# Splitting the deep layers' weights during the expert stage, with other edits and a new order of steps in the deep stage

### What is the reference?

```python
x = _layernorm(x + linear_attention(x))            # 4 heads of 32
x = _layernorm(x + experts(x))                     # 8 experts, top 2, and a shared one; hidden 128
x = _layernorm(x + feature_attention(x))           # 16 heads, causal, learned feature maps
x = _layernorm(x + deep(x))
# deep:
for i in range(6):
    x = attn_layer(shift_tokens(x), Wqkv[i], q_scale[i], k_scale[i], Wo[i]) + x   # 16 heads of 64, window 32
    x = ffn_layer(shift_tokens(x), ln_g[i], ln_b[i], W1[i], b1[i], W2[i], b2[i]) + x   # hidden 341, gated GELU
# attn_layer:
q = l2norm(q) * qs;  k = l2norm(k) * ksc
q = q * cos * scale + rotate_half(q) * sin * scale
k = k * cos * inv + rotate_half(k) * sin * inv
# ffn_layer:
xn = (x - mu) / jnp.sqrt(var + 1e-05) * g + bln
a, gate = jnp.split(xn @ W1 + b1, 2, -1)
return a * gelu(gate) @ W2 + b2
```

### What does the change do?

The linear stage's end loads the experts' weights and the two operands that the feature stage folds. The expert stage does that fold at its start, loads the feature stage's other weights, multiplies the rotary tables by the q and k scales for all six layers on POOL, and in its second loop streams the deep stage's Wqkv and W1 of all layers through SBUF in 16 units of 1408 columns: ACT rounds (two units per turn of the loop), POOL subtracts, and both parts go to DRAM. Its end puts layer 0's Wqkv parts in SBUF. In the deep stage POOL's DMA queue brings each later layer's parts straight to their place at steps 22 to 47, counted from the last pair but one of the layer, and the tables come in by DMA. Each sine part is one operation in place of two halves. The copy of X to the transposed tile is a DMA. The normalisation of the feed-forward block goes from DVE to ACT, with the negated product of mean and inverse deviation as its bias. b2 is a 86th row of the last tile of W2 against a row of ones. Most of the steps get new numbers.

```diff
@@ -183,6 +188,9 @@
             sp.dma_start(beta[:], w["beta"].rearrange("a b d -> d (a b)")).then_inc(loaded, 16)
             sp.dma_start(bout[:], w["b_out"].rearrange("(o d) -> o d", o=1).to_broadcast([P, D])).then_inc(loaded, 16)
             sp.dma_start(bd[:], c["heads32"]).then_inc(loaded, 16)
+            for to, source in ahead:
+                sp.dma_start(to, source).then_inc(ahead_in, 16)
+            sp.wait_ge(ahead_in, 16 * len(ahead))
         LOADED = 96
...
-def expert_stage(nc, X, c, w):
-    NE = 8
...
+def expert_weights(nc, ctx, c, w, w_next):
+    def sb(name, shape):
+        return ctx.enter_context(nc.sbuf_tensor(name, shape, F32))
+    w13 = sb("e_w13", [P, NE + 1, 2, P])
+    w2 = sb("e_w2", [P, NE + 1, D])
+    gw = sb("e_gw", [P, NE])
+    bias = sb("e_bias", [P, NE])
+    rank = sb("e_rank", [P, NE])
+    wT = sb("e_wT", [P, 2, PAIRS, D])
+    kern = sb("e_kern", [P, 2, PAIRS, HD])
+    loads = [(gw[:], w["gate_w"]), (bias[:], w["expert_bias"].rearrange("(o d) -> o d", o=1).to_broadcast([P, NE])),
+             (rank[:], c["rank8"]), (w13[:, 0:NE, 0], w["w1"]), (w13[:, 0:NE, 1], w["w3"]), (w2[:, 0:NE], w["w2"]),
+             (w13[:, NE, 0], w["sw1"]), (w13[:, NE, 1], w["sw3"]), (w2[:, NE], w["sw2"]),
+             (wT[:, 0], w_next["WqT"].rearrange("(r p) d -> p r d", p=P)),
+             (wT[:, 1], w_next["WkT"].rearrange("(r p) d -> p r d", p=P)),
+             (kern[:, 0], w_next["Kq"].rearrange("(r h) d f -> (h d) r f", h=2)),
+             (kern[:, 1], w_next["Kk"].rearrange("(r h) d f -> (h d) r f", h=2))]
+    return (w13, w2, gw, bias, rank, wT, kern), loads
...
+            def load(u, j):
+                sp.dma_start(plain[:, j], source[:, bass.ds(UNIT * u, UNIT)]).then_inc(plain_in[j], 16)
+            sp.dma_start(rope[:], c["rope"]).then_inc(scales_in, 16)
...
+            for j in range(2):
+                load(j, j)
+            for to, at in ahead:
+                sp.dma_start(to, at).then_inc(ahead_in, 16)
+            sp.wait_ge(roped, count(4 * DEPTH))
+            sp.dma_start(split["table"].rearrange("l p q e k d -> p l (q e k d)"),
+                         ropes[:].rearrange("p l q e k d -> p l (q e k d)")).then_inc(ropes_out, 16)
+            with sp.Fori(0, NI - 1) as i:
+                for j in range(2):
+                    sp.wait_ge(split_low, count(2 * i + j + 1))
+                    sp.wait_ge(scales_in, 48)
+                    load(2 * i + j + 2, j)
+            for j in range(2):
+                sp.wait_ge(high_out[j], 16 * NI)
+                sp.wait_ge(low_out[j], 16 * NI)
...
+            def rotary(l, part):
+                by = qks[:, part, l]
+                pool.tensor_tensor(ropes[:, l, part, 0], rope[:, part, 0], by[:, None].to_broadcast([P, 2, HD]),
+                                   ALU.mult).then_inc(roped, 1)
+                turned = by.rearrange("p (a d) -> p a d", a=2)[:, ::-1][:, None].to_broadcast([P, 2, 2, 32])
+                pool.tensor_tensor(ropes[:, l, part, 1].rearrange("p k (a d) -> p k a d", a=2),
+                                   rope[:, part, 1].rearrange("p k (a d) -> p k a d", a=2), turned,
+                                   ALU.mult).then_inc(roped, 1)
+            def low_unit(i, j):
+                u = 2 * i + j
+                pool.wait_ge(split_high, count(u + 1))
+                if not (isinstance(u, int) and u == 0):
+                    pool.wait_ge(high_out[1 - j], 16 * (i + j))
+                if not (isinstance(u, int) and u < 2):
+                    pool.wait_ge(low_out[j], 16 * i)
+                pool.tensor_tensor(low[:, j], plain[:, j], high[:, j].bitcast(F32), ALU.subtract).then_inc(split_low, 1)
+                pool.wait_ge(split_low, count(u + 1))
+                pool.dma_start(split["hi"][:, bass.ds(UNIT * u, UNIT)], high[:, j]).then_inc(high_out[j], 16)
+                pool.dma_start(split["lo"][:, bass.ds(UNIT * u, UNIT)], low[:, j]).then_inc(low_out[j], 16)
+            pool.wait_ge(scales_in, 48)
+            for l in range(DEPTH):
+                for part in range(2):
+                    rotary(l, part)
+            with pool.Fori(0, NI) as i:
+                stage(i)
+            stage(NI)
+            for j in range(2):
+                low_unit(0, j)
+            with pool.Fori(1, NI - 1) as i:
+                stage(NI + i)
+                for j in range(2):
+                    low_unit(i, j)
+            stage(2 * NI - 1)
+            for j in range(2):
+                pool.wait_ge(high_out[j], 16 * NI - 16)
+                pool.wait_ge(low_out[j], 16 * NI - 16)
+            pool.dma_start(wqkv_hi[:], split["hi"][:, 0:3 * INNER]).then_inc(first_in, 16)
+            pool.dma_start(wqkv_lo[:], split["lo"][:, 0:3 * INNER]).then_inc(first_in, 16)
+            for j in range(2):
+                low_unit(NI - 1, j)
         @block.tensor
...
-            pe.wait_ge(loaded, LOADED)
+            for j in range(4):
+                part, a = divmod(j, 2)
+                if j >= 2:
+                    pe.wait_ge(fold_kept, j - 1)
+                for r in range(PAIRS):
+                    t = pe.matmul(hb[1 + a][:, r * HD:(r + 1) * HD], wT[64 * a:64 * a + 64, part, r],
+                                  kern[64 * a:64 * a + 64, part, r], start=True, stop=True)
+                t.then_inc(folded, 1)
             with pe.Fori(0, NI) as i:
                 turn_x(i)
...
+            def split_unit(u, j):
+                act.wait_ge(plain_in[j], 8 * (u - j) + 16)
+                act.wait_ge(split_low, count(u))
+                act.activation(high[:, j], plain[:, j], ACT.Copy).then_inc(split_high, 1)
             act.preload_act_table(ACT.Silu)
             with act.Fori(0, NI) as i:
...
+                        split_unit(2 * i + j, j)
                     if s < UN:
                         u = UN * i + s
                         k, e = divmod(s, NE + 1)
...
-def feature_stage(nc, X, c, w):
+def feature_weights(nc, ctx, c, w):
+    def sb(name, shape):
+        return ctx.enter_context(nc.sbuf_tensor(name, shape, F32))
+    wf = sb("g_wf", [P, 3 * INNER])
+    wo = sb("g_wo", [P, PAIRS, D])
+    tri = sb("g_tri", [P, 3 * P])
+    loads = [(wf[:, 2 * INNER:3 * INNER], w["Wv"]), (wo[:], w["Wo"].rearrange("(r p) n -> p r n", p=P)), (tri[:], c["causal"])]
+    return (wf, wo, tri), loads
...
-PROJ_STEPS = (-15, -14, -13, -12, -11, -10, -8, -7, -6, 5, 12, 13, 15)
+PROJ_STEPS = (-15, -14, -13, -12, -11, -10, -9, -8, -5, 7, 11, 12, 15)
 TURN_ORDER = [(0, 0, 0), (0, 1, 0), (1, 0, 0), (1, 1, 0), (0, 0, 1), (0, 1, 1), (1, 0, 1), (1, 1, 1)]
-TURN_STEPS = (3, 4, 5, 9, 10, 11, 12, 13)
+TURN_STEPS = (4, 6, 7, 8, 9, 13, 14, 15)
 TURNED_FOR = (4, 8)
 STEPS = 16
-STAGE_STEP = -16
-SINE_STEPS = (-6, -1, 0, 9)
-REDUCE_STEPS = (-12, -9, -7, -5)
-COSINE_STEPS = (-6, -3, 2, 6)
-NEWTON_STEP = -1
-SCALE_STEPS = (3, 6, 9, 12)
-TABLE_STEP = 6
-SCORE_STEPS = (0, 6)
-HIGHEST_STEPS = (4, 9)
-EXP_STEPS = (4, 11)
-TOTAL_STEPS = (7, 11)
-NORM_STEPS = (16, 18)
-FLIP_STEPS = (12, 18)
-MIX_STEPS = (14, 20)
-DRAIN_STEPS = (17, 22)
-OUT_STEPS = (27, 28)
-ADD_ATTN_STEP = 29
+SINE_STEPS = (-10, -9, -4, 3)
+REDUCE_STEPS = (-9, -8, -7, -3)
+COSINE_STEPS = (-5, -4, 2, 7)
+NEWTON_STEP = -2
+SCALE_STEPS = (-2, 1, 3, 5)
+SCORE_STEPS = (0, 5)
+HIGHEST_STEPS = (4, 10)
+EXP_STEPS = (5, 12)
+TOTAL_STEPS = (9, 15)
+NORM_STEPS = (8, 16)
+FLIP_STEPS = (11, 18)
+MIX_STEPS = (13, 21)
+DRAIN_STEPS = (15, 22)
+OUT_STEPS = (25, 26)
+ADD_ATTN_STEP = 28
 B_STAT_STEP = 0
-B_POWER_STEP = 5
-B_BIAS_STEP = 11
-B_NORMAL_STEP = 5
-B_TURN_STEP = 7
-B_AFFINE_STEP = 8
-B_LOW_STEP = 11
-B_HIDDEN_STEPS = (13, 18, 25)
-B_GELU_STEPS = (14, 19, 25)
-B_GATED_STEPS = (15, 20, 26)
+B_POWER_STEP = 1
+B_AWAY_STEP = 7
+B_NORMAL_STEP = 8
+B_TURN_STEP = 13
+B_AFFINE_STEP = 13
+B_LOW_STEP = 14
+B_HIDDEN_STEPS = (17, 20, 24)
+B_GELU_STEPS = (17, 20, 24)
+B_GATED_STEPS = (17, 23, 27)
 B_OUT_STEP = 28
-B_ADD_STEP = 30
-CHUNK_STEPS = (0, 3, STEPS)
-LOW_STEPS = (0, 3, STEPS + 2)
+B_ADD_STEP = 31
+CHUNK_STEPS = (22, 23, 24, 29, 45, 47)
 ROWS = 16
...
         @block.sync
         def _(sp):
             for s in counters:
                 sp.sem_inc(s, 1)
-            sp.dma_start(rope[:], c["rope"]).then_inc(const_in, 16)
             sp.dma_start(mask32, c["mask"][:, 0:P]).then_inc(const_in, 16)
-            sp.dma_start(wqkv, w["Wqkv"][0]).then_inc(wqkv_in, 16)
             sp.dma_start(kept, X[:].rearrange("p b d -> p (b d)")).then_inc(x_kept, 16)
...
-            def load_chunk(l, k):
-                if k < 2:
-                    sp.wait_ge(w1_low, count(l))
-                else:
-                    sp.wait_ge(wqkv_low, count(CHUNKS * l + k - 1))
-                sp.wait_ge(const_in, 32)
-                at = k * 512
-                sp.dma_start(w_ring[:, k % 2], w["Wqkv"][bass.ds(l, 1), :, at:at + 512].rearrange("o d n -> (o d) n"))\
-                    .then_inc(ring_in[k % 2], 16)
-            def load_w1(l):
+            def load_table(l, j):
```

(161 more changed lines are left out.)

210 lines of the change are left out of this document (77 added, 133 removed).

### Where does the old version spend its time?

How to read it: one execution, slowest core, us unless ns; L and a number is a source line. 1 busy time by engine, 2 the same in 40 slices (tenths; PEclk the granted TensorE clock), 3 DMA queues, 4 the chain that set the end, 5 groups by cost and what they waited for, 6 DMA issues and landing times. The chain is left out here.

```text
span 5129.9 us, 175146 instructions
## 1 busy us (share of the span) xinstructions
PE 4355.0 (85%) x70208; PEld 3374.6 (66%) x70208; DVE 4164.4 (81%) x6496; ACT 3012.5 (59%) x5346; POOL 2948.1 (57%) x1813
## 2 busy tenths in 40 slices
PE   5796899999489888888888887988889889888895
PEld 3564677788267666667666666766666666666674
DVE  5343899997798879889888888989889889888884
ACT  3463333332366667677667666767667667666662
POOL 0001666664576657666666666666666666666661
PEclk9797899999799989999899999999999999999997
DMA  0000000000132322222232222232223232223222
GB/s 20 14 0 22 1 0 0 0 0 1 57 71 53 66 61 60 64 62 53 59 75 60 54 65 60 58 75 53 54 59 73 58 67 54 61 60 66 51 63 59
DMA packets 208041, 241.89 MB, mean 47 GB/s; under 512 B 86286, under 2 KB 109836, under 8 KB 206988
## 3 DMA queue, kind: packets, MB, share of 16 engines
q1 hardware_dynamic: 207372, 231.73, 20.0%
HBM read 26.12 MB, written 4.19 MB: 6 GB/s over the span
## 5 line engine op out<-in xcount | busy, mean ns | idle before, releaser
L2053 POOL TENSOR_TENSOR raw<-raw,rs 128x1024 f32<-128x1024 f32 x384 | 749.8, 1959 | 916.6 <-DVE rs L1868 468.5
L2043 POOL TENSOR_TENSOR spare<-raw,table 128x512 f32<-128x512 f32 x768 | 1023.9, 1361 | 134.4 <-DVE raw L1847 107.9
L1465 PE MATMUL shared<-wqkv_lo,xT_hi 128*128 128x512 f32 x1152 | 569.3, 494 | 151.4 <-DVE xT_lo L1877 80.5
L1840 DVE TENSOR_TENSOR raw<-raw,table 128x1024 f32<-128x1024 f32 x384 | 679.6, 1770 | 13.0 <-POOL spare L2043 7.1
L1689 ACT ACTIVATE raw<-shared 128x512 f32<-128x512 f32 x768 | 463.8, 604 | 239.4 <-PE shared L1467 229.2
L1847 DVE TENSOR_TENSOR raw<-raw,spare 128x1024 f32<-128x1024 f32 x384 | 588.0, 1531 | 13.2
L1520 PE MATMUL trn<-ident,raw 128*128 128x128 f32 x3072 | 494.5, 285 | 106.5 <-POOL raw L2053 75.1
L1520 PEld LDWEIGHTS trn<-ident,raw 128*128 128x128 f32 x3072 | 359.7, 144 | 303.8 <-POOL raw L2053 88.6
L1834 DVE TENSOR_REDUCE ss<-spare 128x16 f32<-128x1024 f32 x384 | 455.1, 1185 | 17.5 <-ACT spare L1694 17.5
L1466 PE MATMUL shared<-wqkv_hi,xT_lo 128*128 128x512 f32 x1152 | 463.6, 402 | 5.1 <-issue 5.0
L1694 ACT ACTIVATE spare<-shared 128x512 f32<-128x512 f32 x768 | 463.9, 604 | 3.1 <-DVE ss L1834 2.9
(11 more groups left out here) (200 smaller groups left out, 9931.8 us busy)
## 6 DMA issues: line engine op xcount, KB each, us to landing
Vw<-V SPq DMA_DIRECT2D x1344, 128.0 KB
Vw<-V SPq DMA_DIRECT2D x192, 64.0 KB
w_ring<-in_L_ffn_Wqkv SPq DMA_DIRECT2D x30, 256.0 KB, 3.0
xs<-X SPq DMA_DIRECT2D x48, 128.0 KB
xs<-X SPq DMA_DIRECT2D x48, 127.0 KB
wo<-in_L_ffn_Wo SPq DMA_DIRECT2D x6, 512.0 KB, 4.1
X<-in_L_attn_x SPq DMA_DIRECT2D x16, 128.0 KB, 2.5
x_before_deep<-X SPq DMA_DIRECT2D x1, 2048.0 KB, 13.7
```

The source lines that it names most:

```text
L1465: pe.matmul(to, a_hi, b_lo, start=True, stop=False)
L1840: dve.tensor_tensor(x, x, table[:, part, 0, k][:, None, :].to_broadcast([P, H, HD]), ALU.mult).then_inc(cos_part, 1)
L2043: pool.tensor_tensor(dst[:, :, a], src[:, :, 1 - a], table[:, part, 1, k, 32 * a:32 * a + 32][:, None, :].to_broadcast([P, H, 32]), ALU.mu ...
L2053: pool.tensor_tensor(x, x, rs[:, at:at + H][:, :, None].to_broadcast([P, H, HD]), ALU.mult).then_inc(rotated, 1)
```

### How fast was the old version?

| | before |
|---|---|
| kernel, median of 3 runs (lowest to highest) | 5129.57 us (5123.31 to 5130.92) |
| the profiled execution's own time | 5131.73 us |
| its span in the trace | 5129.9 us |
| PE, PEld busy share | 85%, 66% |
| DVE, ACT, POOL busy share | 81%, 59%, 57% |
| mean DMA rate | 47 GB/s |

### What was expected?

No engine is full: PE and DVE bound the deep stage together, PE waiting for chains through DVE and POOL. 5130 - 30 (openings) - 35 (boundaries) - 125 (steady pairs) = 4940 us, range 4830 to 5060.

### What happened to the run time?

Faster: a run takes 3.4% less time than it did.

The kernel after takes 4951.44 us, median of 4 runs (4947.97 to 4954.48), against 5126.44 us before (5122.81 to 5130.92, 4 runs). The ratio is 0.9656 with a 95% interval of 0.9641 to 0.9672: 3.4% faster, 175 us. The profiled execution spans 4948.6 us.

The account below looks back on a forecast made before the run.

Parts of the forecast that it names:

- 35 us for the layer boundaries: Deep stage, between layers: splits on ACT and POOL go, five boundaries gain some 7 us each, 35 us in all.
- 125 us for the steady pairs: Deep stage pairs: PE's share rises, each pair takes 2.6 us less, 125 us over 48 pairs.
- 30 us for the openings: Stage openings: 30 us in the deep and 15 us in the feature stage gained, perhaps 15 us paid back; net 30 us.
- five boundaries give some 7 us each: Layer boundaries: PE busy 65.1 of 80 us with a layer's last pair, 73.0 in the next; 35 us gained.
- I take its share to rise from 88% to 91 or 92%: Deep stage pairs: PE's busy work stays at 66.6 us, its share rises, a pair takes 72.9 us, 2.6 us less.
- POOL's lighter work: Each pair: sine halves become one pass, 0.7 us off, eight times, 5.4 us; the copy and b2 go too.
- DVE's lighter work: Each pair: DVE loses four norm operations of 1.31 us, 5.2 us, and has slack.
- ACT gains them and has room: Each pair: ACT, busy 68% in a steady stretch, can take the four norm operations that DVE loses.
- The 5.2 us a pair for the norm on DVE: Each pair: four norm operations of 1.31 us leave DVE, 5.2 us.
- with the parts in SBUF I expect 30 us of that to go: Deep stage's opening: PE is busy 12 of 60 us while weights arrive and are split; 30 us to be gained.
- this exchange would leave nothing (15 us either way): Feature stage's loads and folds, done earlier, give about 15 us; the expert stage pays perhaps 15 us back.
- The slower side: Deep stage: X's copy by queued DMA and new orders cost PE 1.5 us a pair; about 5150 us; slower, chance 0.06.

### Why the total was right and three of its terms were not

The kernel was forecast at 4940 us and took 4951 us. The direction held. That the sum held is luck: of its three terms, 35 us for the layer boundaries were 150 us, 125 us for the steady pairs were 24 us, and 30 us for the openings were 8 to 10 us, and the errors offset each other.

**The main cause is the weight work that left the layer boundaries.** In the kernel before, the last pair of each layer took 93.4 us on average against 74.9 us for a pair in the loop. ACT rounded six chunks of the next Wqkv (0.62 us each) and POOL subtracted (1.27 us each), each in its fixed place. POOL stood 143.5 us over five boundaries waiting for ACT's part, with the scaling of q and k behind it in program order. PE then starved: in such a pair it was idle 20.3 us against 7.8 us in a loop pair, waiting for POOL's scaled q and k, its softmax weights and its copy of X. And it was busy 73.1 us against 67.1 us for the same matmuls, at a granted clock of 0.87 against 0.97. So 12.5 us of the excess were waiting and 6 us the clock. With the reload and split of Wqkv alone taken out of the kernel before, it ran at a ratio of 0.982, 92 us less. With W1 and the tables kept as well it ran at 0.978, 114 us of the 175 gained. After the change the last pair takes 72.0 us, with PE idle 7.1 us.

Moving that work is not quite the same as dropping it. With everything in the change but the new order and the norm on ACT, the ratio was 0.983, 89 us less. So the weight work is the largest part that the runs show, up to 114 us, but with that work only moved the gain was 89 us, openings included, until the order and the norm changed too.

**The boundaries were forecast at 35 us.** The step that failed is "five boundaries give some 7 us each". It was read from PE's busy time in two fixed 80 us windows, 65.1 and 73.0 us. A busy share in a window shows how full PE was, not how much longer the pair became, and the first window (1900 to 1980 us) lay wholly inside a pair of 92.7 us, so it could not show its length. Measured from one block's start to the next, the last pair was 18 us too long. The three pairs around a boundary fell from 244.9 to 214.9 us, 150 us in five layers. Dropping the weight work from the kernel before took about 109 us (5 x 21.8) off them. The change without the new order and the norm on ACT took 61 us off them (5 x 12.2); its last pair still took 79.3 us. Its chunk loads also stand at other steps, and what holds that pair is open. The other 41 to 89 us come with the new order and the moved norm.

**The steady pairs were forecast at 125 us.** The step that failed is "I take its share to rise from 88% to 91 or 92%: 72.9 us a pair, 2.6 us less". Over the 25 loop pairs of five layers PE's share rose from 89.6% to 90.8%, and they gained 0.7 us each, 17 us in all, with 7 us more in the last layer. Two things were wrong in it. The 75.5 us that it started from was the mean of all pairs, the stretched ones and the short closing ones too; a loop pair took 74.9 us. And PE's busy time was taken as fixed, which it was not: the idle time fell by 1.0 us a pair, but the granted clock fell too, from 0.97 to 0.94, and the busy time rose from 67.1 to 67.4 us. The loop stretches of the five layers after show it: PE was idle 33 to 35 us in each, and they took 366 us at a clock of 0.96 and 375 us at 0.93. Of the reasons given:

- POOL's lighter work gave nothing as far as it was tried. One sine pass took 2.39 us, above the "at most about 2.04 us" forecast, so it saved 0.33 us on each and not 0.7. With the halves put back the ratio stayed at 0.965. Before the change POOL was already waiting 450.8 us for the inverse norms from DVE, and after it waits 605.1 us: the time saved turned into waiting. The copy of X and the addition of b2 were not put back by themselves.
- DVE's lighter work counts only together with the new order. With the norm back on DVE under the new order the ratio was 0.994 and not 0.966. With the norm on ACT under the old order it was 0.994 as well, and there PE waited 76 us for ACT's norm, which stood two steps ahead of its use. With the rest of the change alone, so the norm on DVE and the old order, it was 0.983. So "ACT gains them and has room" was a statement on shares: ACT had room in the sum, and none at that place in its order.
- The 5.2 us a pair for the norm on DVE (four times the median of 1.31 us; by the mean of 1.18 us it is 4.7 us) was not a property of that operation but of what POOL runs beside it. Its durations went from 333 to 1943 ns. In the trace of before, 176 of its 192 instances start while a POOL instruction runs, and every one of them ends 0.08 to 0.09 us after the end of a POOL instruction. The 16 others took 333 to 339 ns. With the norm on DVE in the changed kernel it is the same: 135 such instances under the new order and 86 under the old, all ending so, and the others at 330 to 349 ns. There one sine pass holds POOL for 2.39 us and not 1.36 us, and the norm's operations that started beside it had a median of 2.4 us, against 1.31 us before: the single pass made a norm on DVE dearer. On ACT it takes 495 ns, between 477 and 505, though 170 of the 192 start while a POOL instruction runs. By the Trainium skill's "SBUF — State Buffer", section "Who interferes with whom", a tensor_scalar of VectorE can enter a mode that needs the port pair shared with GpSimd, and whichever comes second blocks until the other's instruction has ended, while ScalarE waits for nobody there. The traces agree, by the 0.08 us on DVE and the 477 to 505 ns on ACT.

**The openings were forecast at 30 us net.** The step that failed is "with the parts in SBUF I expect 30 us of that to go". The deep stage's first projection did start earlier, but by 10.2 us: its masks and the first copy of X still have to come, and that copy, now a DMA, kept PE waiting until 1317 us. The other half, loads and fold of the feature stage, was a plain exchange: the expert stage's closing norm ended 23.9 us later and the feature stage's first projection started at 495.0 us against 494.8 us. The forecast that this exchange would leave nothing (15 us either way) was right.

**The slower side did not come.** The copy of X behind other DMAs was named as the danger, at about 5150 us; by its own terms (48 times 1.5 us more, no gain at the openings, 35 us less at the boundaries) it comes to some 5167 us. In the traces PE waits for that copy once, 33.1 us at the opening, which includes the stage before, and in no steady pair.

How much of the 175 us belongs to "the new order" has no single answer: it depends on where the norm is computed.

### What carries over to other kernels?

Measure a software pipeline by the distance between two starts of the same line, pair by pair, before summing anything: one pair in eight that was 18 us too long was worth more than several microseconds of busy time taken from engines with slack. Work that a filled pipeline must do at a boundary is cheap by its duration and dear by its place: here 11 us of instructions on two engines stretched a pair by 18 us, as each engine works in program order and POOL's later work stood behind its wait. Move it into a stage where that engine is idle. When operations change engines, retune the order with them, and test the two edits in a square: alone, each of them lost 1.1% here. And when an engine gets freer, look at the granted clock as well as at the waits: in the loop pairs most of a 1.0 us saving in PE's idle time stayed, and 0.3 us went back to the clock.

### What did the runs show of the hardware that was not expected?

- The same DVE operation on 128x128, a tensor_scalar, took 333 to 339 ns when no POOL instruction was running at its start, and otherwise ended 0.08 to 0.09 us after the end of a POOL instruction, in 176 of 176 cases before. Its median was 1312 ns before and 340 ns in the changed kernel with the old order and the norm on DVE. The same work on ACT took 477 to 505 ns.
- PE's wait ahead of the mask matmul, 1400 to 4850 us, is the same in both kernels, first before and then after:

```profile
PE sco L1530 <- issue: 92.4, 27, 4.3
```

```profile
PE sco L1622 <- issue: 92.8, 28, 3.7
```

It comes about 3.4 us at a time, 27 and 28 times where the loop turns 30 times, and the trace shows nothing that was waited for. A layer's written-out last and first pair after (72.0 and 69.8 us) are shorter than the middle pairs of the loop (74.1 us). That it is the cost of a loop's turn is a reading and was not tried.

- The weights brought on POOL's queue landed about as fast as those on SyncE's, in a median of 3.1 and 3.2 us after against 3.0 us before, for 256 KB:

```profile
wqkv_hi<-split_hi POOLq DMA_DIRECT2D x30, 256.0 KB, 3.1
wqkv_lo<-split_lo POOLq DMA_DIRECT2D x30, 256.0 KB, 3.2
```

The Trainium skill's "SBUF — State Buffer", section "SBUF: two separate sides", warns that descriptors of such transfers can starve while VectorE runs an operation in a mode with two ports. The medians show no such delay here, nor with the norm back on DVE under the new order (3.1 and 3.2 us). With the old order, where the loads of three chunks are issued in one step, they were 3.7 and about 6 us, with the norm on ACT and on DVE alike, so VectorE's norm is not what delayed them.
